# A convolution's running sums in PSUM, shared banks, and loops written out, in the scan stage of a four-part kernel

## The chip, the cores and the metric

The kernel runs on one core of one Trainium2 chip. The metric is the device time of one execution, in microseconds (us). Three runs of the kernel before gave 2695.33, 2695.63 and 2698.02 us, median 2695.63.

## The reference

The input `x` is 16 sequences of 256 tokens with 256 features; `cond` is 16 vectors of 256. Four parts follow each other: a gated recurrence over time, a mixture of eight experts on its output (`x = x + ffn(...)`), a convolution with a linear state scan, and a two-layer local-attention transformer. The change touches only the third part, and the second half of the addition ahead of it. Cut to that, with `x` the sum `x + experts`:

```python
conv = conv_b + sum(x_pad[:, k:k + L, :] * conv_w[k, 0] for k in range(16))   # conv_w is cond
proj = conv @ Wp + bp                       # 256 -> 128
B_t = softplus(proj[..., :64]);  C_t = tanh(proj[..., 64:])
u = x @ Ws + bs                             # 256 -> 64
state = decay * state + dt * B_t * u        # over the 256 steps of a sequence
y = (C_t * state) @ Wo + bo                 # 64 -> 256
```

All of it is in fp32.

## The kernel before, in words

`build` runs the parts one after the other; each is a block with one instruction list per engine, and the next block begins when the one before has ended on every engine. The lists are written by hand, so the order on each engine is the order in the code, and semaphores order the engines against each other. The scan part is `combine_and_scan` (L708).

It works on pairs of sequences: `n` runs over 8 pairs, a pair is 512 columns, and features lie on partitions (`KD` = 2 halves of 128). Per pair:

- GpSimd `fetch(n)` (L781) gathers the two expert rows of each token from DRAM with indirect DMAs, 8 per pair (4 tiles of 128 tokens, 2 experts). The two gathers of tile `j` wait until `combine(n-1)` has written `whole[j]`, since the buffers `yk` are single.
- VectorE `combine(n)` (L894) waits for each tile's gathers and adds them, weighted, to `x`: four `half` and four `whole` instructions of 256 columns.
- TensorE `turn(n)` (L967) transposes the four `whole` tiles to features on partitions, 8 transposes into the banks `p_x[0]` and `p_x[1]`, one per sequence. It is issued inside `project(n-1)`, after the fourth tap.
- ScalarE `rows_out(n)` (L825) copies each sequence from `p_x` to `x1`, and feature half 1 rounded to fp32r to `x1r[0]`. GpSimd `rest(n)` (L790) writes the remainder to `x1r[1]`; in GpSimd's list it stands behind `fetch(n+1)`.
- The convolution of feature half 0 is VectorE's `convolve(n)` (L905): 16 taps of 128x512, two `tensor_scalar` and fourteen `scalar_tensor_tensor`, in two running sums (even and odd taps), each with two SBUF buffers in turn, and an addition of the two into `conv[q]`.
- The convolution of feature half 1 is folded into TensorE's `project(n)` (L980): per tap three fp32r matmuls with weights scaled by the tap, 48 in all, then a matmul of `conv` in fp32, which is two passes, and the `u` product into `p_u[q]`, four passes. `project(n)` starts when `rest(n)` is done.
- ScalarE `body(n)` (L832) computes softplus and tanh, seven activations and two table loads, ending with `uu`. VectorE `step(n)` (L923) multiplies and scans, seven instructions, ending with `yy`. TensorE `out(n)` (L997) multiplies `yy` with `Wo`, four passes, and ScalarE's `out(n)` (L847) copies the two results to `x2`.

The lists are skewed. VectorE: `combine(0)`, `convolve(0)`, `combine(1)`, then for each n from 0 to 5 `combine(n+2)`, `convolve(n+1)`, `step(n)`, then `convolve(7)`, `step(6)`, `step(7)`. TensorE: `turn(0)`, `project(0)`, `turn(1)`, then for n from 0 to 5 `project(n+1)` with `turn(n+2)` inside and `out(n)`, then `project(7)`, `out(6)`, `out(7)`. ScalarE: `rows_out(0)`, `rows_out(1)`, then for n from 0 to 5 `body(n)`, `rows_out(n+2)`, `out(n)`, then `body(6)`, `out(6)`, `body(7)`, `out(7)`. The stretch from n = 0 to 5 is a hardware loop of three rounds of two pairs on VectorE, ScalarE and TensorE, with addresses that depend on the loop register; GpSimd's and SP's lists are written out. SP writes each finished pair of `x1` to DRAM and loads the rows of `x` two pairs ahead. After `rest(7)`, GpSimd writes the first inputs of the transformer (L1069, L1072).

PSUM has eight banks: `p_bc`, `p_u`, `p_2` and `p_x`, two each.

## Time and profile before

| | |
|---|---|
| median of three runs | 2695.63 us |
| the profiled execution | 2697.68 us |
| its span, first to last instruction | 2696.0 us |
| TensorE busy | 2281.7 us, 85% |
| VectorE busy | 1792.0 us, 66% |
| ScalarE busy | 1036.7 us, 38% |
| GpSimd busy | 658.8 us, 24% |
| mean granted clock of TensorE | 0.940 |
| scan stage, first to last instruction | about 1105 to 1329 us |

Times inside the profile are microseconds from the start of the span. "Busy" adds up the time that an engine's instructions take; a share near 100% in a stretch means the engine has no gaps there, and does not say that it sets the pace. A timeline row gives start, length, line of the code, destination and sources, and in brackets the idle time before it with what ended it. Rows of consecutive instructions of one line are merged ("x14"). The end of an instruction in the profile lies a little after the start of the next one, so the pace of a chain is read from starts.

### The profile page before, as it was taken

Reading aid. Unit: us, or ns where it says so; the run is one execution under the profiler, and the core shown is the slowest. Engines: PE = TensorE matmul, PEld = TensorE weight load, DVE = VectorE, ACT = ScalarE, POOL = GpSimd, SP = SyncE. Lnnn points to the kernel's source line nnn. Section 1 sums busy time; section 2 is a strip of 40 time slices with the busy share of each in tenths; the row PEclk is TensorE's granted clock in tenths of the full one; section 3 lists DMA queues with packets and bytes.
Section 4 is the critical chain, followed back from the end, with each engine's and each line's share of the span. In section 5 each row is a group of like instructions: output and inputs, shape, how many; then the busy total and the mean of one; then the engine's idle time right before and its main releaser. Section 6 shows DMA issues by size and latency. Waiting matters only on the chain.

```text
span 2696.0 us, 56710 instructions
## 1 busy us (share of the span) xinstructions
PE 2281.7 (85%) x22074; PEld 1844.2 (68%) x22074; DVE 1792.0 (66%) x5382; ACT 1036.7 (38%) x3115; POOL 658.8 (24%) x518
## 2 busy tenths in 40 slices
PE   6888888800799999677679999999898999999997
PEld 5777777700799999555357666667666676666675
DVE  4555555520777676588566877787876778877874
ACT  2333333300222222134243455554444444555542
POOL 0000000044000000387143312233523332233430
PEclk9999999965899999788788999999998899999999
DMA  5000000014423221332200000000001000000000
GB/s 220 3 3 3 3 3 3 3 66 100 116 77 103 86 69 41 90 107 68 71 1 1 1 1 1 1 1 1 24 9 36 12 13 9 17 17 17 13 16 16
DMA packets 62350, 97.33 MB, mean 36 GB/s; under 512 B 13851, under 2 KB 47215, under 8 KB 61023
## 3 DMA queue, kind: packets, MB, share of 16 engines
q1 hardware_dynamic: 48919, 68.24, 8.0%
q0 software_dynamic: 8832, 25.64, 3.1%
q8 instruction: 167, 2.74, 0.4%
q10 hardware_dynamic: 4352, 0.07, 0.2%
q14 instruction: 80, 0.66, 0.1%
HBM read 59.38 MB, written 34.54 MB: 35 GB/s over the span
## 4 chain that ended last, share of the span: by engine, by line
PE 29%; DVE 15%; ACT 4%; issue 2%; POOL 0%; DMA 0%; ACTq 0%; DVEq 0%; POOLq 0%
PE bank L1340 6%; PE bank L1356 5%; PE bank L1414 4%; PE bank L1313 3%; PE bank L1390 2%; DVE qk_rows L1602 2%; PE bank L1403 2%; DVE ss L1607 2%; PE bank L1383 2%; PE bank L1381 1%; PE bank L1369 1%; DVE pr L1647 1%; DVE xn_raw L1674 1%; DVE pr L1635 1%; DVE rs L1605 1%
## 5 line engine op out<-in xcount | busy, mean ns | idle before, releaser
L1258 POOL TENSOR_TENSOR qk_rows<-qk_rows,rs 128x512 f32<-128x512 f32 x128 | 165.0, 1289 | 812.1 <-DVE rs L1606 812.1
L602 ACT ACTIVATE gelu<-p_h,b 128x360 f32<-128x360 f32 x192 | 107.8, 561 | 289.7 <-PE p_h L550 289.7
L446 POOL DMA_INDIRECT slots<-rows,put x64 | 62.5, 977 | 585.1 <-DVEq L1781 565.9
L1635 DVE CUSTOM_DVE_ANT_0 pr<-bank,mask 128x128 f32<-128x128 f32 (+1 forms) x512 | 158.3, 348 | 65.0 <-PE bank L1383 62.7
L1313 PE MATMUL bank<-wqkv_hi,hs_hi 128*128 128x512 f32 x384 | 165.9, 432 | 12.4 <-DVE wqkv_lo L1179 12.4
L1340 PE MATMUL bank<-xn_hi,w1f_hi 128*128 128x512 f32 (+1 forms) x352 | 147.4, 419 | 27.1 <-ACT on L1508 21.8
L564 PE MATMUL p_y<-w_hi,hid_hi 128*120 128x256 f32 x576 | 162.9, 283 | 0.0
L1531 ACT ACTIVATE sq<-bank 128x512 f32<-128x512 f32 x128 | 76.4, 597 | 223.3 <-PE bank L1313 180.2
L564 PE MATMUL p_y<-w_hi,hid_lo 128*120 128x256 f32 x576 | 161.5, 280 | 0.0
L564 PE MATMUL p_y<-w_lo,hid_hi 128*120 128x256 f32 x576 | 161.4, 280 | 0.0
L271 DVE SCALAR_TENSOR_TENSOR keep<-t_f,cell 128x32 f32<-128x32 f32 x256 | 49.5, 193 | 159.8 <-ACT t_f L208 159.8
L208 ACT ACTIVATE t_f<-p_f 128x32 f32<-128x32 f32 x256 | 50.4, 197 | 269.0 <-PE p_f L136 269.0
L1313 PE MATMUL bank<-wqkv_hi,hs_lo 128*128 128x512 f32 x384 | 153.7, 400 | 0.0
L1313 PE MATMUL bank<-wqkv_lo,hs_hi 128*128 128x512 f32 x384 | 153.7, 400 | 0.0
L1263 POOL TENSOR_TENSOR qk_rows<-qk_rows,rn 128x512 f32<-128x512 f32 x128 | 150.3, 1209 | 11.4 <-ACT rn L1542 11.4
L1390 PE MATMUL bank<-ident,pr 128*128 128x128 f32 x768 | 112.4, 283 | 42.2 <-DVE pT L1653 28.4
L1340 PE MATMUL bank<-xn_lo,w1f_hi 128*128 128x512 f32 (+1 forms) x352 | 141.8, 403 | 0.0
L1340 PE MATMUL bank<-xn_hi,w1f_lo 128*128 128x512 f32 (+1 forms) x352 | 141.1, 401 | 0.0
L1390 PEld LDWEIGHTS bank<-ident,pr 128*128 128x128 f32 x768 | 84.4, 142 | 82.7 <-DVE pr L1648 62.3
L550 PE MATMUL p_h<-xin_hi,w_hi 128*128 128x360 f32 x384 | 127.6, 332 | 8.1 <-DVE w_lo L622 5.4
L136 PE MATMUL p_f<-h_hi,wr_hi 128*128 128x16 f16 x1024 | 70.6, 179 | 70.4 <-DVE h_hi L279 70.4
L1573 ACT ACTIVATE pr<-pr,mx 128x256 f32<-128x256 f32 x256 | 127.2, 497 | 0.0
(281 smaller groups left out, 7391.2 us busy)
## 6 DMA issues: line engine op xcount, KB each, us to landing
w_raw<-in_L_ffn_W SPq DMA_DIRECT2D x16, 1024.0 KB, 7.4
slots<-zero SPq DMA_DIRECT2D x9, 960.0 KB, 21.3
rin<-slots SPq DMA_DIRECT2D x24, 360.0 KB, 4.0
expert_rows<-yout POOLq DMA_DIRECT2D x24, 360.0 KB, 4.2
xt<-in_xT_tb SPq DMA_DIRECT2D x4, 1024.0 KB, 9.8
xr<-in_x_rows SPq DMA_DIRECT2D x8, 512.0 KB, 4.3
x_kept<-x SPq DMA_DIRECT2D x16, 256.0 KB, 2.5
x_chunk<-x_kept SPq DMA_DIRECT2D x16, 256.0 KB, 2.8
```

Of the source, the lines that this page charges most:

```text
L550: last = nc.tensor.matmul(out, w1[q][a][:, k, j * P:(j + 1) * P], xin[c % 2][b][:, k, :], start=(k == 0 and a + b == 0), stop=(k == KD - 1 ...
L564: last = nc.tensor.matmul(p_y[s][:, :], hid[c % 2][a][:, j, s * SUB:(s + 1) * SUB], w2[q][b][:, j, :], start=(j == 0 and a + b == 0), stop ...
L602: nc.scalar.activation(gelu[u % 3][:, :], p_h[u % 3][:, :], ACT.Gelu, bias=b1[c // CPE][:, j:j + 1]).then_inc(gelu_ready, 1)
L1258: nc.gpsimd.tensor_tensor(t, t, rs[m % 2][:, :], ALU.add).then_inc(added, 1)
L1263: nc.gpsimd.tensor_tensor(heads(t), heads(t), rn[:, m // 2, m % 2, :].unsqueeze(2).broadcast_to([P, HEADS, DH]), ALU.mult).then_inc(normed, 1)
L1313: last = mm(bank[QB(m)][:, :], tok, wqkv[b][:, k, w * INNER:(w + 1) * INNER], start=(k == 0 and a + b == 0), stop=(k == KD - 1 and a == 1))
L1340: last = mm(out, w1[a][:, k, o:o + size], xn[b][:, k, :], start=(k == 0 and a + b == 0), stop=(k == KD - 1 and a == 1))
L1356: last = mm(bank[DOWN_BANKS[m]][:, :], w2[a][0:FSZ[c], c, m * P:(m + 1) * P], hh[b][c][0:FSZ[c], :], start=(c == 0 and a + b == 0), stop=( ...
L1390: last = tr(bank[PT_BANKS[g]][:, c * P:(c + 1) * P], pr[g][b % 3][:, c * P:(c + 1) * P], ident[:, :])
L1414: last = mm(bank[m][:, :], wo[a][:, c, m * P:(m + 1) * P], oT[b][:, c, :], start=(c == 0 and a + b == 0), stop=(c == HC - 1 and a == 1))
L1573: S(t[:, WIN:SC], t[:, WIN:SC], ACT.Exp, scale=-1.0, bias=mx[:, b, g, 1:2], accum_out=rsum[:, b, g, 1:2]).then_inc(probs_ready, 1)
L1635: last = V.tensor_tensor_reduce(out=pr[g][b % 3][:, i:j], in0=bank[S_BANKS[g]][:, i:j], in1=mask[:, i:j], scale=-1.0, scalar=3e38, op0=ALU ...
```

## The change

The two running sums of `convolve` lie in two PSUM banks, `acc[0]` and `acc[1]`, and are updated in place. Tap 14, the last of the even sum, writes to `conv[q]` in SBUF, and the final addition takes `conv[q]` and the odd sum. `p_u[0]` and `p_u[1]` become the lower and the upper 64 partitions of one bank `p_uu`, and `p_x` is one bank in place of two: `turn(n, s)` transposes one sequence, waits until ScalarE has copied the sequence before it out of the bank, and is issued after taps 3 and 8 of `project(n-1)`, one sequence each. The three hardware loops become Python loops, so the instructions are written out with fixed addresses.

```diff
--- before.py
+++ after.py
@@ -718,17 +718,18 @@
     wpk = wpr[2]
     sp_a = sb("sp_a", [NS, 2]); sp_e = sb("sp_e", [NS, 2]); sp_l = sb("sp_l", [NS, 2]); sp_v = sb("sp_v", [NS, 2])
     prod = sb("prod", [NS, 1]); decay = sb("decay", [NS, L]); bias = sb("bias_bc", [P, 1])
-    acc = [[sb(f"acc{q}_{r}", [P, PAIR, L]) for r in range(2)] for q in range(2)]
     conv = [sb(f"conv{q}", [P, PAIR, L]) for q in range(2)]
     zz = [sb(f"zz{q}", [NS, C2]) for q in range(2)]; az = sb("az", [NS, C2]); ez = sb("ez", [NS, C2]); lz = [sb(f"lz{q}", [NS, C2]) for q in range(2)]
     ct = [sb(f"ct{q}", [NS, C2]) for q in range(2)]; uu = [sb(f"uu{q}", [NS, C2]) for q in range(2)]
     rz = sb("rz", [NS, C2]); bt = sb("bt", [NS, C2]); d1 = sb("d1", [NS, C2]); st = sb("st", [NS, C2])
     yy = [sb(f"yy{q}", [NS, C2]) for q in range(2)]
     p_bc = [pb(f"p_bc{q}", [P, C2]) for q in range(2)]
-    p_u = [pb(f"p_u{q}", [NS, C2]) for q in range(2)]
+    p_uu = pb("p_uu", [P, C2])
+    p_u = [p_uu[q * NS:(q + 1) * NS, :] for q in range(2)]
+    acc = [pb(f"p_acc{q}", [P, PAIR, L]) for q in range(2)]
     p_2 = [pb(f"p_2{q}", [P, PAIR, L]) for q in range(2)]
-    p_x = [pb(f"p_x{q}", [P, KD, L]) for q in range(2)]
-    p_b = p_x[0][:, 0, 0:1]
+    p_x = pb("p_x", [P, KD, L])
+    p_b = p_x[:, 0, 0:1]
     ydram, get, cw, ident = mem["ydram"], mem["get_seq"], mem["cw_seq"], mem["ident"]
     TILES = PAIR * L // P
     yk = [[sb(f"yk{k}_{j}", [P, D]) for j in range(TILES)] for k in range(TOP)]
@@ -826,8 +827,8 @@
             for s in range(PAIR):
                 act.wait_ge(x1_turned, PAIR * n + s + 1)
                 b = bass.ds(n * PAIR + s, 1)
-                nc.scalar.activation(x1[:, :, b, PAD:LP].rearrange("p k o t -> p k (o t)"), p_x[s][:, :, :], ACT.Copy).then_inc(x1_out, 1)
-                nc.scalar.activation(x1r[0][:, b, PAD:LP].rearrange("p o t -> p (o t)"), p_x[s][:, 1, :], ACT.Copy).then_inc(x1_out, 1)
+                nc.scalar.activation(x1[:, :, b, PAD:LP].rearrange("p k o t -> p k (o t)"), p_x[:, :, :], ACT.Copy).then_inc(x1_out, 1)
+                nc.scalar.activation(x1r[0][:, b, PAD:LP].rearrange("p o t -> p (o t)"), p_x[:, 1, :], ACT.Copy).then_inc(x1_out, 1)
 
         def body(i, q):
             n = 2 * i + q
@@ -842,7 +843,7 @@
             act.wait_ge(exp_ready, n + 1)
             nc.scalar.activation(lz[q][:, :], ez[:, :], ACT.Ln, bias=1.0).then_inc(ln_ready, 1)
             act.wait_ge(u_sum, n + 1)
-            nc.scalar.activation(uu[q][:, :], p_u[q][:, :], ACT.Identity, bias=bs[:, :]).then_inc(u_ready, 1)
+            nc.scalar.activation(uu[q][:, :], p_u[q], ACT.Identity, bias=bs[:, :]).then_inc(u_ready, 1)
 
         def out(i, q):
             n = 2 * i + q
@@ -853,7 +854,7 @@
 
         rows_out(0)
         rows_out(1)
-        with act.Fori(0, NP_ // 2 - 1) as i:
+        for i in range(NP_ // 2 - 1):
             for q in range(2):
                 body(i, q)
                 rows_out(i * 2 + q + 2)
@@ -909,16 +910,16 @@
                 a = acc[k % 2]
                 if k < 2:
                     if k == 0:
-                        V.tensor_scalar(a[0][:, :, :], tap(0, i * 2 + q, k), cnd[:, 0, k:k + 1], cb[:, 0:1], ALU.mult, ALU.add).then_inc(part, 1)
+                        V.tensor_scalar(a[:, :, :], tap(0, i * 2 + q, k), cnd[:, 0, k:k + 1], cb[:, 0:1], ALU.mult, ALU.add).then_inc(part, 1)
                     else:
-                        V.tensor_scalar(a[0][:, :, :], tap(0, i * 2 + q, k), cnd[:, 0, k:k + 1], None, ALU.mult).then_inc(part, 1)
+                        V.tensor_scalar(a[:, :, :], tap(0, i * 2 + q, k), cnd[:, 0, k:k + 1], None, ALU.mult).then_inc(part, 1)
                 else:
                     dve.wait_ge(part, TAPS * n + k - 1)
-                    V.scalar_tensor_tensor(a[(k // 2) % 2][:, :, :], tap(0, i * 2 + q, k), cnd[:, 0, k:k + 1],
-                                           a[1 - (k // 2) % 2][:, :, :], ALU.mult, ALU.add).then_inc(part, 1)
+                    to = conv[q] if k == TAPS - 2 else a
+                    V.scalar_tensor_tensor(to[:, :, :], tap(0, i * 2 + q, k), cnd[:, 0, k:k + 1],
+                                           a[:, :, :], ALU.mult, ALU.add).then_inc(part, 1)
             dve.wait_ge(part, TAPS * n + TAPS)
-            r = (TAPS // 2 - 1) % 2
-            V.tensor_tensor(conv[q][:, :, :], acc[0][r][:, :, :], acc[1][r][:, :, :], ALU.add).then_inc(conv_ready, 1)
+            V.tensor_tensor(conv[q][:, :, :], conv[q][:, :, :], acc[1][:, :, :], ALU.add).then_inc(conv_ready, 1)
 
         def step(i, q):
             n = 2 * i + q
@@ -946,7 +947,7 @@
         dve.wait_ge(padded, KD + 2)
         convolve(0, 0)
         combine(1, 1)
-        with dve.Fori(0, NP_ // 2 - 1) as i:
+        for i in range(NP_ // 2 - 1):
             combine(i * 2 + 2, 0)
             convolve(i, 1)
             step(i, 0)
@@ -964,16 +965,15 @@
         nc.tensor.matmul(p_b, wp[:, 1, :], cb[:, 1:2], start=True, stop=True).then_inc(bias_sum, 1)
         pe.wait_ge(setup, TAPS + 2)
 
-        def turn(n):
-            for s in range(PAIR):
-                if not isinstance(n, int) or n:
-                    pe.wait_ge(x1_out, XO * (n - 1) + 2 * s + 2)
-                for h in range(L // P):
-                    j = s * (L // P) + h
-                    pe.wait_ge(whole_ready, TILES * n + j + 1)
-                    for k in range(KD):
-                        last = nc.tensor.transpose(p_x[s][:, k, h * P:(h + 1) * P], whole[j][:, k * P:(k + 1) * P], ident[:, :])
-                last.then_inc(x1_turned, 1)
+        def turn(n, s):
+            if not isinstance(n, int) or n or s:
+                pe.wait_ge(x1_out, XO * n + 2 * s)
+            for h in range(L // P):
+                j = s * (L // P) + h
+                pe.wait_ge(whole_ready, TILES * n + j + 1)
+                for k in range(KD):
+                    last = nc.tensor.transpose(p_x[:, k, h * P:(h + 1) * P], whole[j][:, k * P:(k + 1) * P], ident[:, :])
+            last.then_inc(x1_turned, 1)
 
         HALVES = ((0, 0), (0, 1), (1, 0))
 
@@ -986,12 +986,12 @@
                 for a, b in HALVES:
                     nc.tensor.matmul(p_bc[q][:, :], wpr[a][:, k, :], x1r[b][:, bass.ds(n * PAIR, PAIR), k:k + L],
                                      start=(k == 0 and a + b == 0), stop=False)
-                if k == 3 and more:
-                    turn(n + 1)
+                if k in (3, 8) and more:
+                    turn(n + 1, k // 8)
             pe.wait_ge(conv_ready, n + 1)
             nc.tensor.matmul(p_bc[q][:, :], wp[:, 0, :], conv[q][:, :, :], start=False, stop=True).then_inc(bc_sum, 1)
             for k in range(KD):
-                last = nc.tensor.matmul(p_u[q][:, :], ws[:, k, :], tap(k, n, PAD), start=(k == 0), stop=(k == KD - 1))
+                last = nc.tensor.matmul(p_u[q], ws[:, k, :], tap(k, n, PAD), start=(k == 0), stop=(k == KD - 1))
             last.then_inc(u_sum, 1)
 
         def out(i, q):
@@ -1003,11 +1003,13 @@
 
         pe.sem_inc(x2_ready, 1)
         pe.wait_ge(bias_ready, 1)
-        turn(0)
+        for s in range(PAIR):
+            turn(0, s)
         pe.wait_ge(padded, KD + 2)
         project(0, 0, False)
-        turn(1)
-        with pe.Fori(0, NP_ // 2 - 1) as i:
+        for s in range(PAIR):
+            turn(1, s)
+        for i in range(NP_ // 2 - 1):
             project(i, 1)
             out(i, 0)
             project(i + 1, 0)
```

## Rows read from the trace of the kernel before

**Rows 1.** The page, first line: the span.
```profile
span 2696.0 us, 56710 instructions
```

**Rows 2.** The chain of waits, around the scan stage's end: start us, length us, what.
```profile
1329.06 6.10 DMA wqkv_raw<-in_L_ffn_wqkv
```

**Rows 3.** Who waited for whom, 1100 to 1345: us in total, times, longest.
```profile
DVE half L898 <- DMA yk<-expert_rows,get_seq: 33.0, 20, 4.8
...
PE p_bc L987 <- POOL x_lo L794: 30.8, 6, 9.5
```

**Rows 4.** Timeline of VectorE, scan stage: start us, us, instructions, idle before.
```profile
1126.10 1.52 DVE L912 TENSOR_SCALAR acc<-x,cnd,cb 128x512 f32<-128x512 f32 x1 [1.92 <-ACT x_hi L830]
...
1127.94 9.35 DVE L917 SCALAR_TENSOR_TENSOR acc<-x,cnd,acc 128x512 f32<-128x512 f32 x14
...
1155.96 0.54 DVE L912 TENSOR_SCALAR acc<-x,cnd,cb 128x512 f32 x1
...
1201.18 1.67 DVE L903 SCALAR_TENSOR_TENSOR whole<-yk,cw_seq,half 128x256 f32<-128x256 f32 x4
...
1202.77 0.54 DVE L912 TENSOR_SCALAR acc<-x,cnd,cb 128x512 f32 x1
...
1203.62 9.36 DVE L917 SCALAR_TENSOR_TENSOR acc<-x,cnd,acc 128x512 f32<-128x512 f32 x14
...
1213.01 0.69 DVE L921 TENSOR_TENSOR conv<-acc 128x512 f32<-128x512 f32 x1
...
1217.02 0.68 DVE L941 TENSOR_TENSOR yy<-st,ct 64x512 f32<-64x512 f32 x1
...
1222.46 2.17 DVE L898 SCALAR_TENSOR_TENSOR half<-yk,cw_seq,xr 128x256 f32<-128x256 f32 x1 [2.90 <-DMA yk<-expert_rows,get_seq]
...
1225.33 1.67 DVE L903 SCALAR_TENSOR_TENSOR whole<-yk,cw_seq,half 128x256 f32<-128x256 f32 x4
...
1274.61 0.55 DVE L912 TENSOR_SCALAR acc<-x,cnd,cb 128x512 f32 x1
```

**Rows 5.** Timeline of GpSimd, scan stage.
```profile
1128.81 1.41 POOL L787 DMA_INDIRECT yk<-expert_rows,get_seq  x1 [0.30 <-issue]
...
1204.13 9.74 POOL L787 DMA_INDIRECT yk<-expert_rows,get_seq  x1 [0.30 <-issue]
...
1223.06 1.28 POOL L794 TENSOR_TENSOR x_lo<-x,x_hi 128x512 fp32r<-128x512 f32 x1
```

**Rows 6.** Timeline of TensorE, scan stage.
```profile
1123.14 1.94 PE L975 MATMUL p_x<-ident,whole 128*128 128x128 f32 x8 [15.54 <-DVE whole L903]
...
1200.26 0.79 PE L987 MATMUL p_bc<-x_hi,wpk_hi 128*128 x1 [4.14 <-POOL x_lo L794]
...
1205.52 1.04 PE L975 MATMUL p_x<-ident,whole 128*128 128x128 f32 x8
...
1214.80 1.02 PE L992 MATMUL p_bc<-conv,wp 128*128 128x512 f32 x2
...
1217.84 1.98 PE L1002 MATMUL p<-yy,wo_s 64*128 64x512 f32 x4 [0.16 <-DVE yy L941]
...
1292.99 2.58 PE L1002 MATMUL p<-yy,wo_s 64*128 64x512 f32 x4 [3.41 <-DVE yy L941]
```

**Rows 7.** Timeline of ScalarE, scan stage.
```profile
1124.82 0.38 ACT L830 ACTIVATE x_hi<-p_x 128x256 fp32r<-128x256 f32 x1
...
1219.10 0.69 ACT L851 ACTIVATE x<-p,bo 128x512 f32 x1 [11.19 <-PE p L1002]
...
1226.49 0.68 ACT L845 ACTIVATE uu<-p_u,bs 64x512 f32<-64x512 f32 x1
```

**Rows 8.** Busy times by stretch, TensorE: stretch, us, busy (instructions), granted clock, DMA, GB/s.
```profile
1200.20:1205.50 5.30, 5.24 (x12) 0.50 0.08 25
```

**Rows 9.** Groups of instructions, VectorE, shapes apart: busy, mean ns, idle before.
```profile
L1684 DVE SCALAR_TENSOR_TENSOR x<-bank,b2f,x 128x512 f32<-128x512 f32 x32 | 23.9, 747 | 38.0 <-PE bank L1356 38.0
...
L391 DVE TENSOR_SCALAR lg<-p_lg 128x256 f32<-128x256 f32 x1 | 0.4, 424 | 5.7 <-DMA keepcol<-in_keepcol 5.7
```

## The prediction

> **What bounds the kernel now.** I read the waits of the scan stage first, then the timelines of its engines, because the change touches nothing outside it. The stage's last instruction ends at 1328.8, and the transformer's first weight load starts at 1329.06 [rows 2]. A block begins when the one before has ended on all engines, so a microsecond taken off the stage is taken off the span of 2696.0 us [rows 1].
>
> In the waits, VectorE's `half` waits 33.0 us in total for gathers, and TensorE's `project` waits 30.8 us for GpSimd's `x_lo` [rows 3]. Both point to GpSimd. VectorE's timeline shows the rhythm: `convolve(1)` starts at 1155.96 and `convolve(6)` at 1274.61, five periods in 118.65 us, 23.7 each. In the period from 1202.77 the convolution lasts to 1213.6 (10.9), `step` to 1217.6 (4.0), and the next convolution starts at 1226.9 (the fourth `whole` takes about 0.4 after 1225.33 + 3 x 0.4). `combine` alone is eight instructions of some 0.4, 3.2 us; here it takes 9.3, with the waits, and one `half` of 2.17 that runs beside `x_lo` [rows 4, 5].
>
> Why are the gathers late? GpSimd's second gather of the period starts at 1204.13 and takes 9.74 us; it ends at 1213.87, 0.17 after `convolve`'s last instruction (1213.01 + 0.69). The other seven start only then, the last is issued at 1223, and `x_lo` follows at 1223.06. All five gathers of this kind, one per period, are 9.07 to 9.74 long and end with the convolution. So the loop that sets the pace is `whole`, then the gather held by `convolve`, six more gathers, landing, `half`, `whole` [rows 4, 5].
>
> What holds it? The trace gives two candidates. In these convolutions each `scalar_tensor_tensor` reads two SBUF tensors. But `convolve(0)` does that too, from 1127.94, and the gathers beside it take 1.0 to 1.4 us [rows 4, 5]. It stands outside the hardware loops, with fixed addresses. So it is either two SBUF inputs, in a form that `convolve(0)` escapes, or the loop's register addresses. The change removes both.
>
> The Trainium skill has the first as a rule ("SBUF — State Buffer", section "Who interferes with whom"): a VectorE instruction with two SBUF inputs contends with a GpSimd instruction that reads SBUF, one with at most one SBUF input does not. The looped convolutions agree with it, `convolve(0)` does not.
>
> **The change part by part.** *Gathers released.* Eight gathers at the unhindered 1.3 us (1.0 and 0.3 between them, as beside `convolve(0)`) take 10.4 us from `whole`, and the last lands some 2 us later, some 12.5 after the convolution's start. VectorE comes back to `combine` after 15.2, so it finds them landed. The wait is gone; it would decide again only above some 1.6 us for each gather with its gap [rows 4, 5].
>
> *The convolution itself.* The fourteen `scalar_tensor_tensor` start 0.67 apart (9.36 / 14). No row writes PSUM from VectorE. The nearest is L1684, the same operation with one input from PSUM, 747 ns, against 744 for the median of L917: nothing for reading. I take nothing for writing too. The other end is that a bank which is read and written takes the columns twice: 512 columns cost 0.54 (0.69 less 0.424, from L921's 512 and L391's 256 columns, twice), so 7.5 us per convolution. The two first taps lose their rate: 0.54 and 0.47 become 0.69 by L391's rate, +0.4. Convolution: 10.9 becomes 11.2 [rows 4, 9].
>
> The Trainium skill speaks against the zero ("Perfetto Trace Analysis", section "Optimizing Scalar/DVE Operations"): VectorE pays about 60 ns of access per instruction on SBUF and 125 on PSUM. For 15 instructions that is an estimated 1.0 us more. The rows for reading don't show it; none shows writing.
>
> *Period of VectorE:* 3.2 + 11.2 + 4.0 = 18.4.
>
> *The shared bank `p_x`.* In the period, the second `turn` waits until ScalarE has copied the first sequence, and ScalarE does that behind `body`. That closes a loop with TensorE: `out` issued, first result 1.1 later (1217.84 to 1219.10 with the start), ScalarE's two copies and `body` to 1227.2, 9.4 after `out`'s start; then the copies of one sequence (0.9), the second `turn` (0.5), 21 matmuls at 0.23 (4.9), `conv` and `u` (1217.7 less 1214.8 = 2.9). Sum 18.6. TensorE alone at the full clock has 48 x 0.23 + 1.0 + 2.9 + 2.0 = 17.0. So this loop, not VectorE, is the last by a hair: 18.6 per period. Queued behind the waiting transposes are those 21 matmuls; VectorE's `step` of the next pair waits for them through `body`, which has slack, and `out` does not [rows 6, 7].
>
> *The clock.* After 4.14 us idle the first twelve matmuls run at 0.5 of the clock, 0.43 apart (1200.26 to 1205.52), then 36 in 8.2 us. With a period of 18.6 the idle pieces are 1 to 1.5 us, so I expect the full clock of 2.4 GHz in place of 1.2 GHz; otherwise twelve matmuls cost 2.4 more, of which the stall on ScalarE covers 1.5, +0.9 per period [rows 6, 8].
>
> *`p_u` in one bank:* the same passes and the same copy; ScalarE already reads partitions 64 to 127 in its tanh. Nothing. *Loops written out:* back edges and register updates lie beside other work, 0.2 here and there; taken as nothing beyond the release above. SP's queue issues the same loads and stores, behind `x1_out`, early enough.
>
> *Start.* `turn(0)` now waits between its sequences: four cold transposes end at 1124.1, ScalarE's copy at 1125.20 (1124.82 + 0.38), four more by 1126.2, copied by 1127.3 instead of 1126.0: +1.2. The gathers of pair 1 stand behind `rest(0)` and VectorE waits for them, so this delay reaches `convolve(1)`: +1.2 [rows 6, 7].
>
> *Five periods:* 118.65 - 5 x 18.6 = 25.65 saved.
>
> *`convolve(6)` and `step(5)`:* from 1274.61 to `out(5)` at 1292.99, 18.4 now, against 15.2 by the sum above; the excess is GpSimd's work for `x_lo` and the transformer beside `step(5)`. I leave half of it: 16.9, 1.5 saved [rows 4, 6].
>
> *End.* From `out(5)` at 1292.99 to 1329.06 are 36.1 us, carried by TensorE's `out(5)` and `project(7)`, then ScalarE, `step(7)` and `out(7)`. The order stays. `out(5)` ran at the low clock, 2.58 against 1.98, and so did twelve matmuls: 2.9 saved [rows 2, 6].
>
> Sum: +1.2 - 25.65 - 1.5 - 2.9 = -28.9. Span 2696.0 to 2667.1. The profiled execution took 2697.68, 2.05 above the median of 2695.63, so the median should become 2666.8.
>
> **The rivals.** *A1, the clock* stays low at each `project`: +0.9 x 5 + 2.9 = 7.4, to 2674. For it: each `project` in the loops starts at the low clock; against: behind 3.6 us or more of idling, where 1 to 1.5 are left [rows 6, 8]. *A2, a small price of writing PSUM*, 0.07 per instruction, near the lower of my two ends: convolution 12.2, period 19.4, +0.8 x 5 + 1 = 5, to 2672. For it: no row of VectorE writes PSUM; against: reading costs nothing [rows 9]. A1 and A2 overlap and end near 2676 together.
>
> *B, the gathers are held all the same.* Then the second gather ends with a convolution that is 0.4 longer: +1.2 + 6 x 0.4 less the small things, +3, 2699. For it: `convolve(0)` shows that two SBUF inputs alone are not the cause, so the cause might be neither of my two. Against: five ends that match the convolution's.
>
> *C, slower: reading and writing one bank in turn.* 7.5 us per convolution: period 3.2 + 18.7 + 4.0 = 25.9 against 23.7, +11; `convolve(0)` +6, `convolve(6)` +4, and in the end TensorE waits for `conv` about 2; with the start +24, 2720. It turns slower from 5 us per convolution, 0.35 per instruction. For it: no row excludes it; against: L1684's 747 ns [rows 4, 9].
>
> A2 is what the Trainium skill's access price above ("Perfetto Trace Analysis") would do here, an estimated 2672; A2's sum stands without it.
>
> **How the numbers follow.** Forecast with its own range of 2661 to 2671: 0.56. A1 0.13 and A2 0.15, 2671 to 2680. B: 0.08. C: 0.05. Other things, better than 2661: 0.03. Range 2660 to 2684: it takes A1 and A2 whole and leaves out B and C. A measurement of this kernel tells 0.2%, 5.4 us, from no change. Faster: 0.56 + 0.28 + 0.03 = 0.87; B is the same, 0.08; C slower, 0.05.
>
> **What would show it.** In the timeline of GpSimd the gathers beside convolutions take 1.0 to 1.5 us and none 9; VectorE's wait for gathers falls from 33 us to about 15, what the first pairs, ahead of 1155, keep. `convolve`'s fourteen start 0.67 apart, the first two taps 0.6. `convolve` starts 18.6 apart. TensorE shows a gap of about 1.5 us before the second `turn`, ended by ScalarE, and a granted clock near 1 from pair 2 on. Wrong would be: a period set by another wait (20 us or more), a low clock at each `project`, taps above 0.75 apart, or a gather that still ends with the convolution.

## The result and the profile after

The changed kernel takes 2666.37 us (median of four runs, 2665.05 to 2666.64) against 2695.48 us (2694.8 to 2698.02) of the kernel before: ratio 0.989, 95% interval 0.9879 to 0.9902, so it is about 1.1% faster. The forecast was 2666.8, its range 2660 to 2684. The profiled execution took 2666.64, its span is 2665.0, against 2696.0 [rows 1].

The waits first, from 1100 to 1312, as in [rows 3] (who waited for whom: us in total, times, longest):

```profile
DVE half L899 <- DMA yk<-expert_rows,get_seq: 17.0, 8, 5.3
...
PE p_bc L987 <- POOL x_lo L795: 6.8, 1, 6.8
```

`half` waits 17.0 us for gathers, not 33.0, and all eight waits lie ahead of `convolve(1)`; TensorE waits for `x_lo` once, 6.8 us, where it waited 30.8. GpSimd's timeline in the period of `convolve(3)` answers to [rows 5]:

```profile
1193.96 1.28 POOL L788 DMA_INDIRECT yk<-expert_rows,get_seq  x1 [6.58 <-DVE whole L904]
1195.55 1.01 POOL L788 DMA_INDIRECT yk<-expert_rows,get_seq  x1 [0.30 <-issue]
1196.86 1.00 POOL L788 DMA_INDIRECT yk<-expert_rows,get_seq  x1 [0.30 <-issue]
...
1204.41 1.31 POOL L795 TENSOR_TENSOR x_lo<-x,x_hi 128x512 fp32r<-128x512 f32 x1
```

No gather is held for 9 us any more; the eight are issued within the convolution, and `x_lo`, which stood at 1223.06, some 20 us after its convolution's start, follows 10 us after it. VectorE's timeline of the period behind it answers to [rows 4]:

```profile
1211.03 1.66 DVE L904 SCALAR_TENSOR_TENSOR whole<-yk,cw_seq,half 128x256 f32<-128x256 f32 x4
1212.61 0.80 DVE L913 TENSOR_SCALAR p_acc<-x,cnd,cb 128x512 f32<-128x512 f32 x1
1213.33 0.73 DVE L915 TENSOR_SCALAR p_acc<-x,cnd 128x512 f32<-128x512 f32 x1
1213.98 7.98 DVE L919 SCALAR_TENSOR_TENSOR p_acc<-x,cnd,p_acc 128x512 f32<-128x512 f32 x12
1221.88 0.73 DVE L919 SCALAR_TENSOR_TENSOR conv<-x,cnd,p_acc 128x512 f32<-128x512 f32 x1
...
1223.31 0.69 DVE L922 TENSOR_TENSOR conv<-conv,p_acc 128x512 f32<-128x512 f32 x1
1223.92 0.42 DVE L927 TENSOR_SCALAR rz<-zz 64x512 f32<-64x512 f32 x1
...
1227.78 1.66 DVE L899 SCALAR_TENSOR_TENSOR half<-yk,cw_seq,xr 128x256 f32<-128x256 f32 x4
1229.37 1.66 DVE L904 SCALAR_TENSOR_TENSOR whole<-yk,cw_seq,half 128x256 f32<-128x256 f32 x4
1230.95 0.80 DVE L913 TENSOR_SCALAR p_acc<-x,cnd,cb 128x512 f32<-128x512 f32 x1
```

No row has a bracket: VectorE never waits. The twelve taps that write PSUM start 0.66 apart ((1221.88 - 1213.98) / 12), like the 0.67 of those in SBUF. From 1212.61 to 1230.95 is a period of 18.34. The windows of two periods say the same, with the clock (stretch, its length, then busy time of PE, weight loads, DVE, ACT and POOL, granted clock, DMA share, GB/s):

```profile
1175.50:1194.00 18.50, 17.36 (x69) 11.29 (x68) 18.33 (x33) 9.59 (x16) 9.63 (x10) 1.00 0.38 114
1212.60:1230.90 18.30, 17.21 (x68) 11.13 (x67) 18.13 (x32) 9.37 (x15) 9.57 (x10) 1.00 0.40 115
```

VectorE is full, TensorE is idle for 1.1 us of a period, and its clock is the full 2.4 GHz where [rows 8] showed 1.2. TensorE's gap is the one that the shared bank makes (timeline of TensorE, answering to [rows 6]; the second row is `out(5)`):

```profile
1201.29 0.66 PE L975 MATMUL p_x<-ident,whole 128*128 128x128 f32 x4 [1.11 <-ACT x_hi L831]
...
1266.24 1.98 PE L1002 MATMUL p<-yy,wo_s 64*128 64x512 f32 x4 [1.65 <-DVE yy L942]
```

To compare kernels I use four marks on VectorE: the stage's first instruction (`wpk_raw`), `convolve(1)`, `convolve(6)` and the first instruction behind the stage (`wqkv_hi`). What lies ahead of the first mark varies by itself, from 1107.0 to 1112.7 in these profiles, and so an absolute time varies by a few microseconds; stage lengths don't have that. Of after:

```profile
1107.09 3.37 DVE L871 TENSOR_SCALAR wpk_raw<-wp,cnd 128x128 f32<-128x128 f32 x16 [6.39 <-PEq L1786]
...
1157.63 0.81 DVE L913 TENSOR_SCALAR p_acc<-x,cnd,cb 128x512 f32<-128x512 f32 x1
...
1249.28 0.80 DVE L913 TENSOR_SCALAR p_acc<-x,cnd,cb 128x512 f32<-128x512 f32 x1
...
1305.53 1.76 DVE L1178 CAST wqkv_hi<-wqkv_raw 128x3072 fp32r<-128x3072 f32 x1 [11.15 <-DMA wqkv_raw<-in_L_ffn_wqkv]
```

The stage is 198.44 us long (1305.53 - 1107.09). In before the two marks are 1107.03 and 1335.26, 228.23. So 29.8 of the span's 31.0 us come from the stage. By its parts, with the forecast's terms:

| part | before | after | change | forecast |
|---|---|---|---|---|
| stage start to `convolve(1)` | 48.93 | 50.54 | +1.6 | +1.2 |
| five periods, to `convolve(6)` | 118.65 | 91.65 | -27.0 | -25.65 |
| `convolve(6)` to `out(5)` | 18.38 | 16.96 | -1.4 | -1.5 |
| `out(5)` to `wqkv_hi` | 42.27 | 39.29 | -3.0 | -2.9 |
| behind the stage | 1360.74 | 1359.47 | -1.3 | 0 |

The last part is 1358.8 (e1) to 1361.8 (e8) in eleven of the twelve experiments below and 1364.1 in the twelfth (e9): it varies without the change.

### The profile page after: what moved, and what is told of

It is laid out like the page before. It is cut to its first block, busy times and chain, and to the rows that moved or that the text cites. A ratio compares the mean times of both kernels' runs of the same rounds, so it can differ in the third digit from the quotient of the medians.

```text
span 2665.0 us, 56117 instructions
## 1 busy us (share of the span) xinstructions
PE 2266.2 (85%) x22074; PEld 1831.1 (69%) x22074; DVE 1779.1 (67%) x5382; ACT 1037.9 (39%) x3115; POOL 604.9 (23%) x518
## 4 chain that ended last, share of the span: by engine, by line
PE 30%; DVE 15%; ACT 4%; issue 2%; POOL 0%; DMA 0%; ACTq 0%; DVEq 0%; POOLq 0%
PE bank L1342 6%; PE bank L1358 5%; PE bank L1416 4%; PE bank L1315 3%; PE bank L1392 2%; PE bank L1405 2%; DVE qk_rows L1604 2%; DVE ss L1609 2%; PE bank L1385 2%; PE bank L1383 1%; PE bank L1371 1%; DVE xn_raw L1676 1%; DVE pr L1649 1%; DVE pr L1637 1%; DVE rs L1608 1%
## 5 line engine op out<-in xcount | busy, mean ns | idle before, releaser
L1265 POOL TENSOR_TENSOR qk_rows<-qk_rows,rn 128x512 f32<-128x512 f32 x128 | 150.4, 1210 | 11.3 <-ACT rn L1544 11.3
```

The source lines that it names most:

```text
L1265: nc.gpsimd.tensor_tensor(heads(t), heads(t), rn[:, m // 2, m % 2, :].unsqueeze(2).broadcast_to([P, HEADS, DH]), ALU.mult).then_inc(normed, 1)
```

## The experiments

Ratios are against the kernel before, run beside each kernel; "period" is the mean of the five.

| kernel | ratio, 95% interval | stage | period | held gather in the periods |
|---|---|---|---|---|
| before | 1 | 228.23 | 23.73 | 9.07 to 9.74 |
| after | 0.989, 0.9879 to 0.9902 | 198.44 | 18.33 | none |
| e1 loops written out alone | 0.9998, 0.9989 to 1.0008 | 226.40 | 23.45 | 9.73, 9.74 |
| e5 VectorE's loop alone | 0.9994, 0.9985 to 1.0004 | 226.70 | 23.41 | 9.73, 9.74 |
| e2 after, with two loops back | 0.9905, 0.9889 to 0.9922 | 200.30 | 18.51 | none |
| e3 after, sums in SBUF | 1.0004, 0.9995 to 1.0014 | 229.84 | 23.65 | 9.73, 9.74 |
| e6 PSUM for two taps only | 0.9975, 0.9964 to 0.9986 | 219.45 | 21.86 | the fourth, 7.69, 7.70 |
| e7 SBUF for two taps only | 0.9918, 0.9889 to 0.9947 | 203.02 | 19.23 | the first, 3.46 |
| e8 odd sum in SBUF | 0.9924, 0.9895 to 0.9952 | 203.95 | 19.19 | none |
| e4 second turn later | 0.9918, 0.9904 to 0.9932 | 203.19 | 18.51 | none |
| e9 gathers ahead of `rest(0)` | 0.9986, 0.9975 to 0.9997 | 224.63 | 22.84 | below |
| e11 a sum ahead of gathers | 0.9997, 0.9986 to 1.0009 | 225.95 | 23.28 | below |
| e12 a memset between gathers | 0.9978, 0.9967 to 0.9989 | 220.35 | 22.53 | below |
| e10 gathers in two buffers | 0.9871, 0.9856 to 0.9887 | 191.90 | 18.34 | 3.8, beside `half` and `whole` |

### What holds the gather: the loops, or where the sums lie

e1 is before with the loops written out.

```diff
-        with dve.Fori(0, NP_ // 2 - 1) as i:
+        for i in range(NP_ // 2 - 1):
...
-        with act.Fori(0, NP_ // 2 - 1) as i:
+        for i in range(NP_ // 2 - 1):
...
-        with pe.Fori(0, NP_ // 2 - 1) as i:
+        for i in range(NP_ // 2 - 1):
```

> The kernel before with its three hardware loops written out and nothing else: sums in SBUF, p_u and p_x in two banks each. Theory P (the sums in PSUM release the gathers, because a tap then reads one SBUF tensor): the second gather of each period still takes 9 to 10 us and ends with the convolution, time 2695, within 3. Theory L (fixed addresses release them): gathers 1.0 to 1.4 us, convolution 10.9, period 3.2 + 10.9 + 4.0 = 18.1, start 1.2 earlier than in the changed kernel, time 2663 to 2666.

e5 is its VectorE part alone. e2 is after with the loops of VectorE and ScalarE back.

> The kernel before with only VectorE's loop written out; ScalarE and TensorE keep theirs. Theory P: held, 2695 within 3. Theory L: what counts is the form of VectorE's own instructions, so gathers free and time within 1 us of e1_loops_only.

> The changed kernel with the hardware loops put back on VectorE and ScalarE; TensorE's list stays written out. Theory P: gathers 1.0 to 1.4 us, period 18.3 to 18.6, time 2666 to 2668. Theory L: one gather per period held to the end of the convolution, time 2696 to 2700. If both parts are needed (neither alone), e1 and e2 both come out near 2695.

e3 is after with the sums in SBUF:

```diff
-    acc = [pb(f"p_acc{q}", [P, PAIR, L]) for q in range(2)]
+    acc = [sb(f"acc{q}", [P, PAIR, L]) for q in range(2)]
```

> The changed kernel with the two running sums back in SBUF (in place, one buffer each); shared banks and written-out lists stay. Theory P: gathers held, 2697 to 2700 (the start's 1.2 us of the shared p_x on top of before). Theory L: gathers free, convolution 10.9, period 18.5 by the loop through the shared p_x, or 18.1 if that loop does not decide; time 2664 to 2667.

Measured: every kernel here whose sums lie in SBUF holds the gather, looped or not; after and e2, whose sums lie in PSUM, hold none, looped or not. GpSimd's timeline of e1 and of e3:

```profile
1206.62 9.73 POOL L787 DMA_INDIRECT yk<-expert_rows,get_seq  x1 [0.30 <-issue]
```

```profile
1210.08 9.73 POOL L788 DMA_INDIRECT yk<-expert_rows,get_seq  x1 [0.30 <-issue]
```

The loops' addresses are out. Written out, the loops give 0.2 to 0.3 us per period (23.73 to 23.45, 18.51 to 18.33), too little to tell in the whole time. e2 took 2673.6, not the 2666 to 2668 expected: in its profile 5.6 us of that lie ahead of the stage's first mark (1112.65 against 1107.09) and 1.9 in the stage. And e3 shows that the rest of the change, without PSUM under the sums, is worth nothing: all of the gain hangs on that one part.

### By the number of taps that read SBUF twice

e6 puts only taps 0 and 1 into PSUM; from tap 4 on both inputs are in SBUF. e7 is its mirror: taps 0 and 1 into SBUF, so that taps 2 and 3 read SBUF twice, all later ones once. e8 keeps the odd sum alone in SBUF: taps with one and with two SBUF inputs alternate.

```diff
 e6
-                    to = conv[q] if k == TAPS - 2 else a
+                    to = conv[q] if k == TAPS - 2 else accs[k % 2]
+                    frm = a if k < 4 else accs[k % 2]
 e8
-    acc = [pb(f"p_acc{q}", [P, PAIR, L]) for q in range(2)]
+    acc = [pb("p_acc0", [P, PAIR, L]), sb("acc1", [P, PAIR, L])]
```

> The changed kernel, but only taps 0 and 1 write PSUM and taps 2 and 3 read it; from tap 4 on each tap reads two SBUF tensors again. Theory T (a tap with two SBUF inputs holds the gather): the second gather, which meets taps 2 and 3, passes in about 1 us, the third is held to the end of the convolution; time 2695 to 2700. Theory S (the hold begins with the two tensor_scalar at SBUF's double rate, which this kernel has no more): all gathers 1.0 us, time 2665 to 2667.

> The changed kernel, but taps 0 and 1 write SBUF at the double rate and taps 2 and 3 read two SBUF tensors; from tap 4 on the sums lie in PSUM. Theory T: a gather is held at most until tap 3 ends, 1.5 us, and nothing shows in the time: convolution 10.9 instead of 11.2, period 18.0 if VectorE decides, 18.6 if TensorE's loop through p_x does; 2664 to 2667. Theory S: a gather is held to the convolution's end, 2695 or more.

> The changed kernel with the odd taps' sum in SBUF and the even taps' in PSUM, so taps with two SBUF inputs and with one alternate. If the hold lasts one instruction at a time, the gathers pass in the gaps, at most 0.7 us late each, and the time is 2666 to 2670. If it outlasts a single tap with one SBUF input, a gather is still some 9 us long and the time 2695 to 2700.

e6, GpSimd and then VectorE:

```profile
1203.73 1.01 POOL L789 DMA_INDIRECT yk<-expert_rows,get_seq  x1 [0.30 <-issue]
1205.05 1.00 POOL L789 DMA_INDIRECT yk<-expert_rows,get_seq  x1 [0.30 <-issue]
1206.36 7.70 POOL L789 DMA_INDIRECT yk<-expert_rows,get_seq  x1 [0.30 <-issue]
...
1203.84 1.39 DVE L921 SCALAR_TENSOR_TENSOR acc<-x,cnd,p_acc 128x512 f32<-128x512 f32 x2
1205.15 6.70 DVE L921 SCALAR_TENSOR_TENSOR acc<-x,cnd,acc 128x512 f32<-128x512 f32 x10
...
1212.44 0.74 DVE L921 SCALAR_TENSOR_TENSOR acc<-x,cnd,acc 128x512 f32<-128x512 f32 x1
```

Taps 2 and 3 read PSUM and SBUF and write SBUF, and the gather that starts beside tap 3 (1205.05) takes 1.00. The first gather that starts inside the taps with two SBUF inputs (1206.36, after 1205.15) is held until they end: the last tap ends at 1213.18, the gather 0.88 later, about the time that a gather takes alone. So it is the second SBUF input, not the write to SBUF. It is the fourth gather and not the third as expected, and the time is 2690.5, below the 2695 to 2700 expected. In before the held gather also ends 0.9 behind the last tap (1213.87, with the tap's end at 1203.62 + 9.36 = 1212.98): it runs beside the final addition, which keeps its 0.69 though it reads SBUF twice. The prediction read it as ending with the convolution.

The first gather of e7 starts in the last `whole` and shows the same end. GpSimd and then VectorE:

```profile
1196.42 3.46 POOL L789 DMA_INDIRECT yk<-expert_rows,get_seq  x1 [5.35 <-DVE whole L905]
...
1197.60 1.41 DVE L921 SCALAR_TENSOR_TENSOR p_acc<-x,cnd,acc 128x512 f32<-128x512 f32 x2
```

It ends at 1199.88, 0.87 behind tap 3 (1199.01), while VectorE goes on with taps that read SBUF once.

The Trainium skill states this ("SBUF — State Buffer", section "Who interferes with whom"): a VectorE instruction with two SBUF inputs contends with a GpSimd instruction that reads SBUF. A gather takes its row numbers from `get_seq`, which lies in SBUF, and e1, e3, e6 and e7 agree with the rule; the gathers that pass beside such taps, further down, do not. For a train of twelve to fourteen such taps the price is one gather, 1.0 alone, of 7.7 to 9.7.

e7 and e8 missed their times upwards, though their gathers pass or are held briefly: 2674.7 for 2664 to 2667, with periods of 19.2 for 18.0 or 18.6, and 2676.2 for 2666 to 2670, with periods of 19.2 too. `x_lo` now meets VectorE in instructions that still read SBUF twice. VectorE of e7:

```profile
1208.76 2.10 DVE L935 SCALAR_TENSOR_TENSOR d<-bt,sp_v,uu 64x512 f32<-64x512 f32 x1
```

`d` takes 2.10 in place of 0.74, beside `x_lo`, which starts at 1209.03. In e8 the last addition takes 1.67 for 0.69. Here VectorE, which has no slack any more, pays 1.0 to 1.4 us beside an `x_lo` of 1.3 to 1.5. That in after `x_lo` (1204.41 to 1205.72) falls on the last taps and the final addition, which reads PSUM too, costs nothing; it begins 1.2 us before `rz`.

### The shared bank and who sets the period

e4 issues the second turn behind tap 11 instead of 8, to take TensorE's wait for ScalarE away.

```diff
-                if k in (3, 8) and more:
-                    turn(n + 1, k // 8)
+                if k in (3, 11) and more:
+                    turn(n + 1, k // 11)
```

> The changed kernel with the second turn issued after tap 11 of project instead of tap 8, so that ScalarE's copy of the first sequence is over by then and TensorE does not stop. If TensorE's loop through the shared p_x sets the period (my sum of 18.6), the period falls to VectorE's 18.3 and more stays open; if VectorE's own instructions set it, the period stays 18.33 and the time 2666, within 1.

The wait is gone, and the periods are 18.33, 18.35, 18.34, 19.18, 18.34: four as in after. So VectorE alone takes 18.33, and TensorE's loop through `p_x` adds nothing to it. The forecast of 2666 was missed upwards, 2673.2. In the fourth period `x_lo` starts beside `rz`, which takes 1.26 for 0.41. From `convolve(6)` to `convolve(7)` GpSimd's instructions now reach the two scans, 3.08 for 1.26, which makes most of the step from 16.83 to 18.35. The later turn alone does not explain the fourth period, since in the other four `x_lo` starts as early as in after, 10.1 behind its convolution's start, and there 11.0 behind it. What sets that period apart is TensorE's clock: its granted clock falls there, eight matmuls or so start 0.43 apart and not 0.23, and the turns come later. It falls again in `convolve(6)`, where the later turn adds its part, and behind `out(5)`. Timeline of e4, GpSimd and VectorE, and its windows at the three places:

```profile
1224.36 1.29 POOL L795 TENSOR_TENSOR x_lo<-x,x_hi 128x512 fp32r<-128x512 f32 x1 [0.89 <-ACT x_hi L831]
...
1224.66 1.26 DVE L927 TENSOR_SCALAR rz<-zz 64x512 f32<-64x512 f32 x1
```

```profile
1212.10:1216.60 4.50, 4.50 (x13) 3.46 (x13) 4.50 (x9) 4.24 (x7) 2.96 (x3) 0.62 0.16 42
1250.40:1253.40 3.00, 3.00 (x9) 2.32 (x8) 3.00 (x6) 2.94 (x5) 0.00 (x0) 0.50 0.00 0
1269.40:1274.10 4.70, 4.70 (x10) 2.52 (x11) 4.70 (x8) 2.94 (x4) 0.00 (x0) 0.64 0.02 5
```

Ahead of the first two, TensorE had waited 0.87 us for `yy`; it did so in two earlier periods too (0.86 and 0.87), and the clock stayed high (1.00 from 1196.9 to 1202.8), so what makes it fall is open. The rest of e4's 4.8 us lies in the stage's start, 0.8, which was not followed, and behind `out(5)`, 1.5, where the third slow stretch lies.

`rz` has one SBUF input. The prediction gave the rule of the Trainium skill ("SBUF — State Buffer", section "Who interferes with whom") as if an instruction with one never contended; the rule there leaves out the modes in which VectorE uses both pairs of ports, and says that they contend. `rz` takes 0.41 for 512 columns where `bt`, with two inputs, takes 0.68, and it does lose time beside `x_lo`, so this trace agrees with the rule as it stands there.

### Why some gathers pass beside taps with two SBUF inputs

`convolve(0)` of before was the open point of the prediction. Three kernels with the sums in SBUF went after it. e9 is e1 with `fetch(1)` ahead of `rest(0)`.

> e1_loops_only with fetch(1) ahead of rest(0) in GpSimd's list, so that the gathers of pair 1 start in VectorE's pause before convolve(0) and run into it, with no x_lo directly ahead. It asks why convolve(0) does not hold its gathers. If the reason is convolve(0) itself (its data or place), they take 1.0 to 1.4 us again; time 2692 to 2697. If the reason is that x_lo ran into the convolution's first tap just before them, one of them is now held for up to 9 us.

Its gathers pass beside `convolve(0)` and beside `convolve(1)` too; from `convolve(2)` on one per period is held, 11.41 and then 9.73. Being the first convolution is thus not the point. e11 is e1 with a sum of 128x512 ahead of some gathers:

```diff
+                if 2 <= n < 4:
+                    pool.wait_ge(whole_ready, TILES * n + 3)
+                    pool.tensor_tensor(scr[:, n - 2, :]..., w, w, ALU.add)
                 fetch(n + 1)
```

> The kernel of e1 (before, with the loops written out; the running sums in SBUF, so all taps but the first two read SBUF twice), with one more GpSimd instruction, a sum of 128x512 from SBUF into a buffer that nothing reads, directly ahead of the gathers of pairs 3 and 4, held back until the third `whole` of the pair before. The gathers of pairs 5 to 7 stand as before and are the control. Theory N (a gather that GpSimd reaches in the flow, directly behind an instruction that reads SBUF beside the convolution, passes; one that it reaches after a wait, as the convolution begins, is held): the gathers of pairs 3 and 4 take 1.0 to 1.3 us, their periods fall to some 19.5, and the stage is 218 to 220 us long against 226.4 of e1. Theory O (the gathers beside convolve(0), and beside convolve(1) in e9, pass for another reason, such as what VectorE or ScalarE does in the first pairs): one gather of each of the five pairs is still held 9 us or more, periods stay at 23.5, and the stage is 226 to 229 us long.

It freed one convolution and not the other. GpSimd of e11:

```profile
1159.84 1.14 POOL L813 TENSOR_TENSOR scr<-wpk_hi 128x512 f32<-128x512 f32 x1 [2.34 <-DVE whole L909]
1161.13 1.01 POOL L788 DMA_INDIRECT yk<-expert_rows,get_seq  x1 [0.15 <-issue]
1162.45 1.42 POOL L788 DMA_INDIRECT yk<-expert_rows,get_seq  x1 [0.30 <-issue]
...
1179.84 11.29 POOL L813 TENSOR_TENSOR scr<-wpk_hi 128x512 f32<-128x512 f32 x1 [6.72 <-DVE whole L909]
```

Beside `convolve(1)` all eight pass, at 1.0 to 1.4. Beside `convolve(2)` the sum itself is held, through the last `whole`, two first taps and fourteen others. Theory N said both pass, theory O neither: both fall as they stood. e12 is e1 with a memset between the first and the second gather.

```diff
+        GAP = {2: (0, 32), 3: (32, 240), 4: (272, 400), 5: (672, 560)}
...
+                    if j == 0 and k == 1 and n in GAP:
+                        lo, w = GAP[n]
+                        pool.memset(scr[:, lo:lo + w], 0.0)
```

> The kernel of e1 (before, with the loops written out; running sums in SBUF) with one GpSimd memset of a buffer that nothing reads between the first and the second gather of pairs 2 to 5: 32, 240, 400 and 560 columns, an estimated 0.15, 0.32, 0.45 and 0.58 us by the memsets of the first pair (0.15 for 32 columns, 0.32 for 240). The gathers of pairs 6 and 7 are the control. In e1 the held gather starts 0.51 us after the first of the fourteen taps (which start 0.67 apart); the ones that pass start, in before 0.87, in e9 0.11, in e11 0.87 us after it. Theory F (it is the moment within a tap at which the gather starts): with gaps of about 0.03 and 0.15 around the memset the second gather starts at about 0.54, 0.71, 0.84 and 0.97, that is 0.54, 0.04, 0.17 and 0.30 into a tap; the 32 columns stay held for 9 us or more, the 240 and 400 columns free it (1.0 to 1.5 us) and the period in which that happens falls by some 4 us; the 560 columns may go either way. Theory N2 (it is enough that the instruction ahead of the gather is not a gather): all four pass, and the stage is some 210 us long against 226.4. Theory O (neither): all four are held and the stage is 226 to 229 us long.

Two of the four memsets tested nothing: pair 2's gathers stand ahead of `convolve(1)`, where VectorE waits, and in pair 4 the first gather, ahead of the memset, was already held 11.42. The other two, 240 and 560 columns, freed their gathers. The 240 columns did so with the second gather starting 0.48 into a tap (1161.07 less 1160.59) and not at the 0.04 that theory F reckoned with. That speaks against F, but 0.48 is only 0.03 from the 0.51 at which e1's gathers are held, so F is not excluded. N2 stands in the two cases that tested it. The stage was 220.35, not 210.

Five of the six passing cases share something: just ahead of the gathers that pass, or of the second of them, a VectorE instruction took longer beside GpSimd. VectorE's timeline of e12, `convolve(1)` and `convolve(3)`:

```profile
1159.94 0.73 DVE L920 TENSOR_SCALAR acc<-x,cnd 128x512 f32<-128x512 f32 x1
...
1204.20 1.38 DVE L920 TENSOR_SCALAR acc<-x,cnd 128x512 f32<-128x512 f32 x1
```

| convolution whose gathers pass | VectorE instruction ahead of them that took longer | for |
|---|---|---|
| before, `convolve(0)` | tap 0, 1.52 [rows 4] | 0.54 |
| e9, `convolve(0)` | none: tap 0 took 0.55, tap 1 0.48 | |
| e9, `convolve(1)` | the four `whole`, 2.67 | 1.67 |
| e11, `convolve(1)` | tap 0, 1.26 | 0.54 |
| e12, `convolve(1)` | tap 1, 0.73 | 0.48 |
| e12, `convolve(3)` | tap 1, 1.38 | 0.48 |

Where a gather is held beside `convolve`, in before, e1, e3, e5, e9, e11 and e12, taps 0 and 1 have their 0.53 to 0.55 and 0.47 to 0.49, and `whole` its 1.67. But e9's `convolve(0)` has these lengths too, and its gathers pass. GpSimd and then VectorE of e9:

```profile
1128.07 1.22 POOL L787 DMA_INDIRECT yk<-expert_rows,get_seq  x1 [0.31 <-issue]
1129.60 1.02 POOL L787 DMA_INDIRECT yk<-expert_rows,get_seq  x1 [0.30 <-issue]
...
1135.93 1.28 POOL L794 TENSOR_TENSOR x_lo<-x,x_hi 128x512 fp32r<-128x512 f32 x1
...
1127.94 0.48 DVE L914 TENSOR_SCALAR acc<-x,cnd 128x512 f32<-128x512 f32 x1
1128.34 10.76 DVE L917 SCALAR_TENSOR_TENSOR acc<-x,cnd,acc 128x512 f32<-128x512 f32 x14
```

Its fourteen taps take 10.76 for 9.36, but the 1.4 us are lost beside `x_lo`, which stands behind the eight gathers: the taps ahead start 0.66 apart up to the one at 1135.62. There the gathers had begun while VectorE waited for ScalarE, ahead of tap 0. Nor is it enough that a gather has got in: in before the first gather of a period runs beside the last `whole` and taps 0 and 1 in 1.37, and the second, 0.30 later, is held. So none of these conditions fits all cases, and why some gathers pass beside the same train stays open.

The runs also show why a gather freed this way brings little: it takes away VectorE's waits in `combine`, and the next gather then falls into the last `whole` of a train without gaps and is held longer, 11.4 instead of 9.7. In e12 the periods alternate: 19.5, 24.8, 20.2, 24.7 and 23.4. Only the taps without a second SBUF input free every period.

### A version with a shorter stage

After `convolve(1)` nothing waits in after, but the stage's start still does. e10 gives `yk` two sets of buffers, so that a pair's gathers wait for the pair before the last, and splits `fetch(1)` around `rest(0)`.

```diff
-    yk = [[sb(f"yk{k}_{j}", [P, D]) for j in range(TILES)] for k in range(TOP)]
+    yk = [[[sb(f"yk{q}_{k}_{j}", [P, D]) for j in range(TILES)] for k in range(TOP)] for q in range(2)]
...
-                if n:
-                    pool.wait_ge(whole_ready, TILES * (n - 1) + j + 1)
+                if n > 1:
+                    pool.wait_ge(whole_ready, TILES * (n - 2) + j + 1)
```

> The changed kernel with two sets of gather buffers yk in the SBUF space that the sums left (the gathers of a pair wait for combine two pairs back), and half of fetch(1) ahead of rest(0). In steady state nothing: VectorE sets 18.33. At the start VectorE no longer waits for the gathers of pairs 1 and 2 (some 12 us of idling between 1138 and 1155); then turn(1), behind project(0), is late next, and convolve(1) starts near 1148 instead of 1157.6: time 2656 to 2659. If something else holds the start, 2664 or more.

It takes 2661.36 (2660.13 to 2662.27), 1.3% below before; the forecast of 2656 to 2659 was missed by some 2. Its stage is 6.5 us shorter than that of after. In the whole time the two were not measured side by side, and the intervals of their ratios to before, 0.9856 to 0.9887 and 0.9879 to 0.9902, overlap. `convolve(1)` starts 43.49 after the stage's start instead of 50.54. The forecast had `turn(1)` as the next thing to set this start; its last wait is still one for gathers (VectorE's timeline):

```profile
1146.94 0.88 DVE L902 SCALAR_TENSOR_TENSOR half<-yk,cw_seq,xr 128x256 f32<-128x256 f32 x2 [3.65 <-DMA yk<-expert_rows,get_seq]
1147.90 2.68 DVE L907 SCALAR_TENSOR_TENSOR whole<-yk,cw_seq,half 128x256 f32<-128x256 f32 x4
1150.50 0.80 DVE L916 TENSOR_SCALAR p_acc<-x,cnd,cb 128x512 f32<-128x512 f32 x1
```

The gathers move into `step` and `combine`, most of whose instructions read SBUF twice, and one per period is held there:

```profile
1202.27 3.83 POOL L788 DMA_INDIRECT yk<-expert_rows,get_seq  x1 [0.30 <-issue]
```

It costs nothing, since a whole period lies between a gather and its use: the period is 18.34.

## Why the prediction was right, and where it was not

*What holds the gathers* named two candidates and leaned to neither, because `convolve(0)` spoke against the second SBUF input. e1 and e2 show that the loops' addresses do nothing, e3 and e6 that it was this one; why `convolve(0)` escapes is open. The change removed both, so the time did not depend on the choice. *Gathers released:* gathers of 1.0 to 1.3 us, as worked out. The wait that the first pairs keep is 17.0, where about 15 stood.

*Writing PSUM at no price* was the step that bore the most risk, with ends 7.5 us apart per convolution. It holds: 0.66 apart. Rival C would have shown taps more than 1 us apart, and it is out. Rival A2 asked for 0.07 per instruction and is out too. So is, here, what the Trainium skill's access price would make, an estimated 1.0 us per convolution ("Perfetto Trace Analysis", section "Optimizing Scalar/DVE Operations"): the taps that write PSUM start 0.66 apart, those in SBUF 0.67. The two first taps lost a little more than estimated: tap 0 starts 0.72 before tap 1 and tap 1 0.65 before tap 2, 1.37 together, where the 0.46 and 0.40 of [rows 4] and 0.4 more made 1.25. The convolution is 11.3 against 11.2.

*The period* was put at 18.6, by TensorE's loop through `p_x`, "by a hair" ahead of VectorE's 18.4. It is 18.33, VectorE has no gap in it, and e4, which takes the loop's stall away, has four periods of the same length: VectorE sets it. The step that failed is this ranking. Of the loop's terms, `out`'s start to the second turn, 9.4 + 0.9, was too long: 10.06 (1209.57 to 1219.63), and the stall is 1.1 and not 1.5. The loop's other terms were put at 8.3 and take 8.28 (1219.63 to 1227.91), so measured the two loops tie at 18.33 to 18.34; that it is VectorE's own work which needs this long is what e4 adds. The clock went up as expected. Five times 0.27 are 1.35 us, the larger part of the 2.1 by which the span, 2665.0, lies below the 2667.1 forecast.

*The start* was put at +1.2 and is +1.6. Tap 0 is 1.1 later, and `convolve(1)` 0.5 more. The slower first taps are not shown to be the reason: e3, whose first taps are as fast as those of before, needs 50.74 up to `convolve(1)`, against 50.54 in after. That part lasts 48.7 to 49.9 in the kernels with two banks for `p_x`, and 50.5 to 51.3 in those with one and a single set of gather buffers; the way from the bank to the last 0.5 was not followed. *The end:* `convolve(6)` to `out(5)` was a halved excess, taken without a row; that it came out within 0.1 (16.96 for 16.9) is luck: `rz` and `bt` still lose 1.7 there to GpSimd's work for the transformer. From `out(5)` on, the 3.0 are what the two stretches at the low clock in [rows 6] were worked out to cost; `out(5)` takes 1.98 for 2.58.

*Rival A1*, the low clock, is out: 1.00 in both windows. *Rival B*, gathers held all the same, is out. The sum was 28.9, the stage gave 29.8; the remaining 1.2 of the span, behind the stage, is within what that part does in other kernels. That the median fell within 0.4 us of the forecast is in part luck. The span was missed by 2.1; but the forecast took off the 2.05 by which the profiled execution of before stood above its median, and that of after stands only 0.27 above. The terms are the better test.

## What to carry to other kernels

A train of VectorE instructions with two SBUF inputs can stop GpSimd's gathers for the whole train: look for one gather that takes many times its neighbours and ends about its own length behind the train. A running sum kept in PSUM frees them at no price per instruction of 128x512, and taps 0 and 1, which lose their double rate, cost half a microsecond. Once VectorE is without gaps, a GpSimd sum like `x_lo` (1.3 us) costs it 0.8 to 1.4 us where it meets an instruction with two SBUF inputs, or a `tensor_scalar` at the double rate such as `rz`, so place such work beside instructions that read SBUF once at the plain rate. A second set of gather buffers lets the gathers start ahead of need.

## What the runs showed of the hardware

- A gather, 1.0 us alone, took 3.5 us beside two taps with two SBUF inputs (e7), 7.7 beside twelve (e6) and 9.7 to 11.4 beside fourteen; it ended about 0.9 us behind the last of them. Where it began in `whole` it was held across taps 0 and 1 too (e7, e9, e12).
- In three convolutions of e11 and e12 the gathers ran at 1.0 to 1.4 beside such taps, behind a GpSimd sum or memset beside which tap 0 or 1 took 0.25 to 0.9 us longer. Other gathers passed without that (e9, `convolve(0)`).
- Alternating taps with one and two SBUF inputs hold no gather (e8: 1.0 us each, 1.3 the first).
- VectorE updates a PSUM bank in place at the pace of SBUF: 0.66 us per 128x512, 0.67 before. A `tensor_scalar` from SBUF into PSUM takes 0.72 and 0.65 where it took 0.46 and 0.40 into SBUF.
